# A four-layer graph network on one core: the last sum made in the output itself, and a quarter of the sort's one-hots made by ScalarE

### Which function is being tuned?

```python
x = x + gnn0(layernorm(x))      # segment_sum(edge_weight * h[src], dst)
x = x + ffn0(layernorm(x))
x = x + gnn1(layernorm(x))      # the same edges again
# mixture of experts, top 2 of 8, on layernorm(x):
y = gelu(xe @ W1[e] + b1[e]) @ W2[e] + b2[e]
out = (weights[:, :, None] * sel).sum(axis=1)      # sel: y of the node's two experts
return x + out
```

### What was edited?

The tensor `combined` goes. X is stored to the output itself, the indirect DMAs add to the output (rows beyond the last node are dropped by a bound), and the copy at the end is gone. In the sort, VectorE makes three pieces of `to_row` for a group and ScalarE makes the last five columns: the absolute distance of the row number from each column's number, then relu(1 - distance). ScalarE does this for group g + 2 after the `rec` copy of group g; VectorE gives it the negated row numbers once for each pair of groups.

```diff
-                        dve.tensor_scalar(row_i[0:EP], slot_i[0:EP], 3, P - 1, ALU.logical_shift_right, ALU.bitwise_and)
+                        wait(dve, act_rows, 2 * g - 4)
+                        dve.tensor_scalar(row_i[0:EP], slot_i[0:EP], 3, P - 1, ALU.logical_shift_right, ALU.bitwise_and).then_inc(rows_known, 1)
+                        dve.wait_ge(rows_known, g + 1)
+                        dve.tensor_scalar(minus_row[0:EP, g // 2 % 2, :, :], row_i[0:EP, :, BY_ACT:GC], -1.0, None, ALU.mult).then_inc(rows_known, 1)
...
-                    for q in range(ROW_PIECES):
+                    for q in range(ROW_PIECES - 1):
                         of = slice(q * GC // ROW_PIECES, (q + 1) * GC // ROW_PIECES)
...
+                def last_rows(g):
+
+                    u = g % 2
+                    act.wait_ge(rows_known, 2 * (g // 2) + 2)
+                    for j in range(BY_ACT, GC):
+                        ins = act.activation(to_row[0:EP, u, j, :], columns[0:EP, :], ACT.Abs,
+                                             bias=minus_row[0:EP, g // 2 % 2, u, j - BY_ACT:j - BY_ACT + 1])
+                    ins.then_inc(act_rows, 1)
+                    act.wait_ge(act_rows, 2 * g + 1)
+                    act.activation(to_row[0:EP, u, BY_ACT:GC, :], to_row[0:EP, u, BY_ACT:GC, :], ACT.Relu,
+                                   bias=ones[0:EP, 0:1], scale=-1.0).then_inc(act_rows, 1)
+                last_rows(0)
+                last_rows(1)
                 for g in range(NG):
                     act.wait_ge(permuted, g + 1)
                     act.copy(across[:, g % 2, :], sums_of(g % 2)).then_inc(across_kept, 1)
...
                     act.copy(rec[:, g % 2, :, :, :].rearrange("p d i f -> p f (d i)"),
                              psum[:, 4, 0:2 * SLOT_C].rearrange("p (f c) -> p f c", f=2)).then_inc(rec_kept, 1)
+                    if g + 2 < NG:
+                        last_rows(g + 2)
...
-                        if j % (GC // ROW_PIECES) == 0:
-                            pe.wait_ge(to_row_ready, ROW_PIECES * g + j * ROW_PIECES // GC + 1)
+                        if j % (GC // ROW_PIECES) == 0 and j < BY_ACT:
+                            pe.wait_ge(to_row_ready, (ROW_PIECES - 1) * g + j * ROW_PIECES // GC + 1)
+                        if j == BY_ACT:
+                            pe.wait_ge(act_rows, 2 * g + 2)
...
-                homes = combined.rearrange("(t p) d -> p t d", p=P)
-                sp.dma_start(homes[:, 0:NT + 1, :], X[:]).then_inc(kept, 16)
-                sp.dma_start(homes[:, NT + 1:NT + 2, :], X[:, NT:NT + 1, :]).then_inc(kept, 16)
+                sp.dma_start(by_node(out), X[:, 0:NT - 1, :]).then_inc(kept, 16)
+                sp.dma_start(out[(NT - 1) * P:N, :], X[0:N - (NT - 1) * P, NT - 1, :]).then_inc(kept, 16)
...
-                flat = lambda of: of.rearrange("n d -> (n d)").rearrange("(p f) -> p f", p=P)
-                sp.dma_start(flat(out), flat(combined[0:N, :])).then_inc(finished, 16)
-                sp.wait_ge(finished, 16)
...
-                        pool.indirect_dma_start(combined, bass.IndirectOffsetOnAxis(ap=homes[:, u, j:j + 1].bitcast(U32), axis=0),
-                                                y[:, u, j, :], None, compute_op=ALU.add).then_inc(added[u], 16)
+                        pool.indirect_dma_start(out, bass.IndirectOffsetOnAxis(ap=homes[:, u, j:j + 1].bitcast(U32), axis=0),
+                                                y[:, u, j, :], None, bounds_check=N - 1, oob_is_err=False, compute_op=ALU.add).then_inc(added[u], 16)
```

More of the change, by code:

```diff
@@ L102, in build @@
     expert_table = dram("expert_table", ((NT + 1) * P, D + NE))
-    combined = dram("combined", ((NT + 2) * P, D))
     expert_row = dram("expert_row", (P,), I32)
@@ L262, in build @@
             slot_i, row_i, high_i, column_i = (here(w, [P, 2, GC], I32) for w in ("slot_i", "row_i", "high_i", "column_i"))
+            ROW_PIECES, STATS_PER, XN_FROM, XN_PER = 4, 7, 9, 2
+            BY_ACT = GC - GC // ROW_PIECES
+            minus_row = here("minus_row", [P, 2, 2, GC - BY_ACT])
             to_row = here("to_row", [P, 2, GC, P])
@@ L293, in build @@
             ranked, slots_read = sem("ranked"), sem("slots_read")
-            to_row_ready = sem("to_row_ready")
+            to_row_ready, rows_known, act_rows = sem("to_row_ready"), sem("rows_known"), sem("act_rows")
             permuted, across_kept, turned, rec_kept = (sem(w) for w in ("permuted", "across_kept", "records_turned", "rec_kept"))
@@ L298, in build @@
             stored = [sem(f"xn_stored{u}") for u in range(4)]
-            ROW_PIECES, STATS_PER, XN_FROM, XN_PER = 4, 7, 9, 2
             def columns_of(b):
```

### Where does the old version spend its time?

How to read it: one execution, slowest core, us unless ns; L and a number is a source line. 1 busy time by engine, 2 the same in 40 slices (tenths; PEclk the granted TensorE clock), 3 DMA queues, 4 the chain that set the end, 5 groups by cost and what they waited for, 6 DMA issues and landing times. The chain is left out here.

```text
span 3559.6 us, 55687 instructions
## 1 busy us (share of the span) xinstructions
PE 2637.7 (74%) x15311; PEld 2230.0 (63%) x15311; DVE 2620.9 (74%) x6603; ACT 1008.7 (28%) x2073; POOL 2187.6 (61%) x2147
## 2 busy tenths in 40 slices
PE   6898466666666665999957777766667479999995
PEld 4777344445444444889945555555555379999995
DVE  6999565666666666969967777777777768888884
ACT  0111000000000002645401111111111368888884
POOL 0455677777777773345467777777777135555553
PEclk9999677887878877999978888888888689999998
DMA  3010433333333331001133333333333447777776
GB/s 97 11 44 30 123 104 105 105 105 104 105 105 105 104 105 58 1 3 37 48 105 113 112 113 112 112 112 111 113 113 111 145 143 212 214 212 210 216 208 169
DMA packets 165115, 396.52 MB, mean 111 GB/s; under 512 B 45596, under 2 KB 95910, under 8 KB 151327
## 3 DMA queue, kind: packets, MB, share of 16 engines
q0 software_dynamic: 99072, 234.31, 24.4%
q1 hardware_dynamic: 65823, 159.62, 13.8%
HBM read 350.37 MB, written 49.67 MB: 112 GB/s over the span
## 5 line engine op out<-in xcount | busy, mean ns | idle before, releaser
L1082 POOL DMA_INDIRECT g_got<-table,e_source x1568 | 1494.0, 953 | 506.6 <-issue 455.6
L1175 PE MATMUL psum<-g_got,g_route 128*128 x3328 | 1075.4, 480 | 660.3 <-DMA g_got<-table,e_source 272.2
L1175 PEld LDWEIGHTS psum<-g_got,g_route 128*128 128x128 f32 x3328 | 753.1, 237 | 907.2 <-issue 784.7
L1108 DVE TENSOR_TENSOR A<-A,psum 128x256 f32 x1664 | 698.6, 420 | 527.1 <-PE psum L1175 346.0
L1091 DVE TENSOR_SCALAR g_route<-columns,e_local,e_weight 128x128 f32<-128x128 f32 x1664 | 472.2, 363 | 17.8 <-issue 12.9
L369 POOL DMA_INDIRECT records<-rec,place x120 | 151.0, 1259 | 219.4 <-issue 177.7
L143 PE MATMUL psum<-e_xt_hi,e_w_hi 128*128 128x256 f32 x832 | 239.9, 288 | 34.4 <-DVE e_w_lo L1978 26.0
L1583 POOL TENSOR_TENSOR f_ht_lo<-f_ht,f_ht_hi 128x512 fp32r<-128x512 f32 x100 | 133.6, 1339 | 188.6 <-ACT f_ht_hi L1532 182.7
L1865 POOL DMA_INDIRECT combined<-e_y,e_homes x104 | 204.5, 1966 | 58.5 <-POOL e_homes L1861 42.7
L143 PE MATMUL psum<-e_w_hi,e_ht_hi 128*128 128x256 f32 x832 | 236.2, 284 | 3.3 <-DVE e_w_lo L1986 3.1
L145 PE MATMUL psum<-e_xt_hi,e_w_lo 128*128 128x256 f32 x832 | 234.6, 282 | 0.0
(11 more groups left out here) (420 smaller groups left out, 5153.0 us busy)
## 6 DMA issues: line engine op xcount, KB each, us to landing
e_w<-in_m_w SPq DMA_DIRECT2D x104, 1024.0 KB, 5.7
g_got<-table,e_source POOLq DMA_INDIRECT x1568, 2.7
expert_table<-g_normal SPq DMA_DIRECT2D x52, 128.0 KB, 2.0
combined<-X SPq DMA_DIRECT2D x1, 6400.0 KB, 20.5
table<-xn SPq DMA_DIRECT2D x49, 128.0 KB, 1.7
out<-combined SPq DMA_DIRECT2D x1, 6250.0 KB, 22.4
X<-in_x SPq DMA_DIRECT2D x1, 6144.0 KB
table<-f_ring SPq DMA_DIRECT2D x24, 256.0 KB, 2.1
```

The lines of the kernel that those rows point to most:

```text
L1082: pool.indirect_dma_start(got[:, c % RING, :], None, rows, bass.IndirectOffsetOnAxis(ap=source[:, c:c + 1].bitcast(U32), axis=0)).then_inc ...
L1108: dve.tensor_tensor(to, to, sums_of(c), ALU.add).then_inc(added, 1)
L1175: ins = pe.matmul(sums_of(c), route[:, c % (GB + GSEM), :], row(got, at[j % GSEM]), start=True, stop=True)
```

### How fast was the old version?

| what | value |
|---|---|
| median of 3 executions | 3559.09 us (3557.14 to 3561.04) |
| the profiled execution, its own time | 3561.4 us |
| its span | 3559.6 us |
| TensorE busy | 74% of the span |
| VectorE busy | 74% |
| ScalarE busy | 28% |
| GpSimd busy | 61% |
| sort, stretch 270 to 300 us: busy TensorE / VectorE / ScalarE / GpSimd | 25.40 / 29.62 / 6.68 / 16.57 us |
| sort, stretch 300 to 330 us: the same | 27.13 / 29.52 / 4.97 / 16.65 us |
| granted TensorE clock in these two stretches | 1.00 and 0.94 |
| first and last matmul of `to_row` and `value` begin | 87.1 and 353.5 us |
| first and last scatter of `records` begin | 100.3 and 376.2 us |

### What was predicted before the run?

The prediction took the path to change at the closing copy, which runs alone, and in the sort, where scatters stand behind a fully busy VectorE: 3559.1 - 22.5 - 14 = 3522.6 us; predicted 3522 us, range 3508 to 3540.

### Faster or slower?

The edit hardly moved the run time (-0.44%).

The kernel after takes 3543.36 us (median of 5, 3540.15 to 3545.78) against 3558.88 us before (median of 5, 3556.32 to 3561.04). The ratio is 0.9956, 95% interval 0.9941 to 0.9970: 15.5 us saved, where 37 us were forecast. The range of 3508 to 3540 us misses the median by 3.4 us.

What follows compares the result with a forecast made beforehand.

Steps and rivals of the forecast that it cites:

- The copy at the end goes whole, 22.5 us: Kernel's end: nothing else runs during the copy of sums to the output, so removing it saves 22.5 us.
- Adding to the output is as cheap as adding to the other tensor: Kernel's end: adds go to another tensor of the same kind, so nothing is subtracted from the 22.5 us.
- VectorE's piece of the one-hots, 30 us in all, less 4 us for the negations: Sort: one of four pieces goes, 40 x 0.75 us, against twenty negations; VectorE could be done 26 us earlier.
- The sort gains 14 of these 26 us: Sort: scatters stand behind VectorE, so 39 x 0.37 = 14 us of its 26 us are gained.
- The estimate of 6.7 us a group: Sort: estimated period between groups' scatters after the change, from single scatters of 1.29 us, and 1 us at the end.
- The mean of 7.07 us: Sort before the change: average time between groups' scatters, (376.2 - 100.3) / 39.
- ScalarE's work fits beside the copies and the normalisation: Sort: ScalarE's five distances and one relu, an estimated 2.6 us a group, fit beside its other work.
- The strongest way to the other side, a loop of 8.2 us a group through ScalarE: Sort: scatter, ScalarE, TensorE and turn form one loop; sort 44 us longer, kernel 3581 us; chance of slower 0.03.

### Why was the prediction wrong?

The kernel had been forecast to save 36.5 us, 22.5 at the end and 14 in the sort, and saved 15.5 us. The end gave 18.4 us. The sort gave nothing, and its last scatter began 3.5 us later. The main cause is a chain of landings: GpSimd starts a group's scatters only when those of the group before have landed, and ScalarE's new work, put ahead of its normalised tiles, sent their 128 KB stores out beside a group's last scatter, whose landing then came later. With the one-hots put elsewhere in ScalarE's order, the last scatter began at 371.0 or 366.5 us, in place of 379.7 us (376.2 us in the kernel before).

**The copy at the end goes whole, 22.5 us: right in kind, too large by 4 us.** With the change at the end alone, the sort left as it was, the kernel was 17.3 us faster (ratio 0.9952, interval 0.9936 to 0.9968); by the traces the time from the last add's start to the end fell from 26.7 to 8.3 us. The copy had hidden GpSimd's closing drain, whose row starts with the last pair of indirect DMAs and took 9.7 us, until 3540.9 us in the kernel before; with the copy gone the drain ends the kernel, 5.2 us after SyncE has seen the last add land. The prediction said that nothing else ran beside the copy; the trace of the kernel before has the drain there, though not among the busy times.

**Adding to the output is as cheap as adding to the other tensor: right.** The median of an add's issue is 1880 ns; it was 1904 ns.

**VectorE's piece of the one-hots, 30 us in all, less 4 us for the negations: right as a size.** With two of each group's three scatters left out in both kernels, the change in the sort moved the last scatter from 361.2 to 336.3 us, 24.9 us, where 26 us had been forecast for VectorE. ScalarE's part, estimated at 2.6 us a group, measured 1.57 us for five distances and 0.83 us for the relu.

**The sort gains 14 of these 26 us: this is the step that failed most.** The term was 39 groups x (7.07 - 6.7) us. The last scatter came 3.5 us later, 17.5 us off the forecast; with the sort's change alone the kernel took 3568.48 us, 6.1 us more than before (ratio 1.0018, interval 1.0008 to 1.0028). The estimate of 6.7 us a group reckoned with cheaper issues and put nothing down for a later landing. The issues did get cheaper (a mean of 1291 ns fell to 1141 ns between 200 and 340 us), but the gap from a group's last issue to the next group grew from 2.27 to 3.08 us, and groups 9 to 33 (of 40, counted from 0; in this stretch ScalarE also normalises X and SyncE stores the tiles) began 7.12 us apart.

Most of the miss goes back to the place of ScalarE's work: with its one-hots behind the tiles, or ahead of its wait for the landing, the last scatter came 8.7 or 13.2 us earlier than in the kernel after, which is 5.1 or 9.7 us earlier than in the kernel before. Even the better of the two stays 4.3 us short of the 14. The starting figure was off as well. The mean of 7.07 us was itself a little too large: 376.2 us is the start of the last group's third scatter, and from first scatter to first scatter it is (372.8 - 100.3) / 39 = 6.99 us. It was also raised by the first groups (7.69 us apart) and by the last gap, 9.66 us between the starts of groups 38 and 39. Between groups 9 and 33, where the records of every group but three lay ready over 5 us ahead, the chain took 6.71 us a group before any change, so there a faster VectorE had almost nothing to win.

That the chain of landings caps the gain is shown by the kernels with one of a group's three scatters: there the same change is worth 24.9 us.

The Trainium skill, in "Perfetto Trace Analysis", section "DMA Instruction — SWDGE (GPSIMD)", says that the end which the profiler shows for such a DMA is the end of descriptor generation, not of the data. This case's trace agrees: in the kernel after the median row of a scatter is 0.97 us long, and from issue to landing the median is 3.2 us. A sum of GpSimd's busy time therefore leaves about half of this chain out: three issues of 1.14 us in a period of 7.12 us.

**ScalarE's work fits beside the copies and the normalisation: it fitted in time, but not in place.** The 2.4 us of one-hots ahead of the normalised tiles moved the 128 KB stores from the first scatters of a group to its last. The stores' landing went from 1.7 to 2.7 us, and groups 9 to 33 went from 6.71 to 7.12 us apart. With the tiles made ahead of the one-hots, both numbers went back (1.7 us, 6.69 us apart), and the kernel was at 0.9922 of before (interval 0.9909 to 0.9936) in place of 0.9956 (0.9941 to 0.9970). The packets agree, in one profile for each of six kernels: where a store's packets ran beside the end of a group's last issue, that scatter landed 2.34 us behind the issue (median of 61), and elsewhere 1.25 us (median of 83). Why the landing of the scatter comes later is not shown.

The Trainium skill, in "DMA: Bandwidth & Descriptors", section "Queues, rings and completion order", says that each DMA engine goes round between its queues packet by packet. The packet records agree with it: with a store's packets beside them, a scatter's still begin 0.57 us behind the end of its issue, as without. Only the landing moves: the gap behind a group's last issue is 2.3 to 2.6 us with the stores early and 3.1 to 3.5 us with them late.

**The strongest way to the other side, a loop of 8.2 us a group through ScalarE: it did not come.** The prediction had seen that ScalarE makes its part of a group's one-hots only behind a copy that waits for a landing. In the kernel after TensorE did wait 18.5 us of 140 us for ScalarE. But from group 9 on every group's records lay ready 3.6 us or more ahead of its scatters, so the loop did not hold them. With the one-hots put ahead of ScalarE's wait for the landing, TensorE's wait for them was gone and groups 9 to 33 were still 6.64 us apart.

What stays open: some 3 us that came back between the sort and the experts' first add, and 2 us lost again from there to the last add, of which a lower TensorE clock (0.86 against 0.98 in the last 12 us of matmuls) made some 1.5 us. The code there is the same; granted clocks of stretches differ both ways (0.84 after and 0.85 before from 1880 to 2700 us; 0.84 and 0.82 from 1740 to 1880 us), and five executions of the kernel before lie within 5 us. One kernel's sort also differs from profile to profile: 376.2 and 378.0 us at the last scatter with the sort as before, 379.7 and 384.3 us with it changed, so the size of the loss is less sure than its cause. The first nine groups differ too: group 9 began at 169.4 us in the kernel before and at 163.8 us with the same sort and only the end changed, and yet group 33 began at 330.6 and 330.5 us.

### What carries over to other kernels?

Before work is moved off an engine without idle time, look at the consumer's own loop: where an indirect DMA waits for the landing of the last one, take the period from issue to issue in a stretch where its input lies ready, and compare that with the busy engine's period; the gain ends there. Count such a period from the same scatter of each group, and leave out the first groups and the last. New work on a half-idle engine also moves everything that is behind it in that engine's order, stores above all, so put it behind what starts a transfer, or ahead of a wait that it does not need.

A last copy may hide the end of other things. Before it is taken out, read when the closing drains of all engines end; the time until the later of those is what stays.

### What did the runs show of the hardware?

- GpSimd's closing drain took 9.63 to 9.72 us in the six kernels with all scatters, from about the issue of the last pair of indirect DMAs on. In the four without the copy it ended 5.2 us after SyncE had seen the last add land. TensorE's took 2.2 to 2.3 us, the others about 0.5 us or less.
- A scatter took GpSimd 0.96 us at the shortest. Its mean between 200 and 340 us was 1.29 us in the kernel before and 1.14 us in the kernel after, where VectorE idles more; with the one-hots ahead of ScalarE's wait it was 1.23 us. The median from issue to landing did not fall with it (3.1 and 3.2 us).
- A scatter whose issue ended while a store of 128 KB was moving landed 2.34 us later (median); without one, 1.25 us. Its packets began 0.57 us after the issue in both cases.
- Five activations of 128 columns took 1.57 us together though each alone shows 389 ns: their rows overlap, and start some 0.3 us apart. One of 640 columns took 828 ns.
